# A third mask buffer, another order of the round, and rows finished a block earlier in a graph network with experts

## The edit

In the round of layer 1, the cell masks get a third pair of buffers (in the space of `src_t` and `dst_f`, which are loaded again if the branch for left-over edges is taken); units 0, 1, 2, 3 use buffers 0, 1, 2, 1, and what each waits for is set anew. The prefix sums of chunks 3 to 5 come one batch earlier on TensorE and ScalarE, and so does the second product. The pair sums of the marks are made for all chunks, behind the rank of the round before, and the first chunk uses them as the others do. VectorE's list is put in another order: the second values before the first cell masks, the window's sums and the next marks before the masks of unit 1. In layer 2 the rows of a block are normalised in the same turn in which its moments are made, ahead of the next block's sums; transposes and routing go from three blocks behind to two, the groups are posted a block earlier, and the last two groups have 6 and 3 blocks where they had 5 and 4. The schedule of the tiles is made with a third axis where it was a loop over experts, the first two tiles are loaded ahead of the loop, and the norms of the weights are taken earlier. The diff, cut to its core:

```diff
@@ -90,7 +90,7 @@
 NT = 106
 assert NT >= (2 * N + NE * (P - 1)) // P and N + P <= REGION
 EPS_LN = 1e-5
-SIZES = (8, 8, 8, 8, 8, 5, 4)
+SIZES = (8, 8, 8, 8, 8, 6, 3)
 FIRSTS = tuple(sum(SIZES[:g]) for g in range(len(SIZES)))
...
@@ -98,7 +98,7 @@
 NOWHERE = 1 << 20
 W13_DMAS, W2_DMAS = 72, 27
 W3_FIRST = PARTS * NBLK * D // 2 - KC * NE * HP
-POSTS = {8 * g + 11: g for g in range(5)} | {NB - 2: 5, NB + 1: 6}
+POSTS = {8 * g + 10: g for g in range(5)} | {NB - 2: 5, NB + 1: 6}
 W3_KEPT, W2_KEPT = 481, 3
...
@@ -170,8 +170,13 @@
         rows = shared[:, 0:SLOTS * JT * D].bitcast(F16).rearrange("p (s j d) -> p s j d", s=SLOTS, j=JT)


-        cell_hot = [[shared[:, (2 * r + q) * hot_cols:(2 * r + q + 1) * hot_cols].bitcast(BF16).rearrange("p (g n t) -> p g n t", g=CELLS, t=2)
-                     for q in range(2)] for r in range(2)]
+        def cell_pairs(flat):
+            return flat.bitcast(BF16).rearrange("p (g n t) -> p g n t", g=CELLS, t=2)
+
+        cell_hot = [[cell_pairs(shared[:, (2 * r + q) * hot_cols:(2 * r + q + 1) * hot_cols]) for q in range(2)] for r in range(2)]
+        cell_hot.append([cell_pairs(of[:, 0:hot_cols]) for of in (src_t.bitcast(F32), dst_f)])
+        HOT = (0, 1, 2, 1)
+        CELLS_BY = (4 - BATCHES, 2, 8 - BATCHES, 6)
         slot_hot = [shared[:, 4 * hot_cols + j * third_cols:4 * hot_cols + (j + 1) * third_cols].bitcast(BF16).rearrange("p (g n t) -> p g n t", g=THIRD // 2, t=2)
...
@@ -690,14 +700,17 @@
                 sp.dma_start(w2_rows(c), w2_src[:, c]).then_inc(w2_loaded, 16)
             sp.wait_ge(fill_ready, 1)
             fill(sp, 0)
+            sp.wait_ge(sched_ready, 1)
+            first_rows = [sp.value_load(sched_i[0:1, 1, r:r + 1], min_val=0, max_val=NE * REGION - P) for r in range(2)]
             wait_rows_stored(sp)
             for g, size in enumerate(SIZES):
                 sp.wait_ge(scattered[g], 32 * size)
-
-            sp.wait_ge(sched_ready, 1)
             sp.wait_ge(fills_landed, 16 * NE)
-            with sp.Fori(0, NT // 2, 1) as i:
+            for r in range(2):
+                sp.dma_start(xg[:, r], lists[bass.ds(first_rows[r], P), :]).then_inc(tile_loaded[r], 16)
+            with sp.Fori(0, NT // 2 - 1, 1) as k:
                 for r in range(2):
+                    i = k + 1
                     row = sp.value_load(sched_i[0:1, 1, bass.ds(2 * i + r, 1)], min_val=0, max_val=NE * REGION - P)
...
@@ -763,6 +776,12 @@

             root(1, rstd[:], tmp[:])
             act.wait_ge(weights_loaded, 16 * 5)
+            junk = xg.rearrange("p r d -> p (r d)")
+            for n, of in enumerate((gw[:, 0].rearrange("p k n -> p (k n)"), gw[:, 1].rearrange("p k n -> p (k n)"), b1col[:])):
+                nc.scalar.activation(junk[:, 0:of.shape[1]], of, ACT.Square, accum_out=squares_of_w[:, n:n + 1]).then_inc(weights_squared, 1)
+                act.wait_ge(weights_squared, n + 1)
+            act.wait_ge(norms_summed, 1)
+            nc.scalar.activation(norms_of_w[:], psNorms, ACT.Sqrt).then_inc(norms_rooted, 1)
             act.wait_ge(shifts_made, 1)

...
@@ -892,12 +904,12 @@
                         scale_agg(d - 1)
                     if q == 2 and not first:
                         cut_agg(d - 1, 1 - dr)
-                    if q == 4 and not first:
-                        keep_product(d - 1, 1 - dr, stores)
                     if q == 3 and slots_of_next:
                         keep_slots(d + 1, 1 - dr, first)
-                    if bucket and q < 5:
-                        for c in ((0,), (1,), (2,), (3, 4), (5,))[q]:
+                    if q == 3 and not first:
+                        keep_product(d - 1, 1 - dr, stores)
+                    if bucket and q < 4:
+                        for c in ((0,), (1,), (2, 3), (4, 5))[q]:
                             keep_prefix(d + 2, c)

...
@@ -965,16 +978,16 @@
                 nc.scalar.activation(prob[:, some], work[:, some], ACT.Exp).then_inc(exp_made, 1)

             for b in range(NB + 2):
-                if b < NB:
-                    norm(b)
+                if b >= 2:
+                    turned_t(b - 2)
+                    logits_of(b - 2)
                 if 1 <= b <= NB:
                     std(b - 1)
                     store_rows(b - 1)
-                if b >= 2:
-                    turned_t(b - 2)
-                    logits_of(b - 2)
                 if b in POSTS:
                     exps(POSTS[b])
+                if b < NB:
+                    norm(b)

...
@@ -1078,20 +1091,13 @@
                 nc.tensor.matmul(psPrefix[:, 0:CHUNK].rearrange("p (g t) s -> p g t s", t=2), less_upper[:],
                                  marks_buf[:, g:g + CHUNK // 2, 0:NB].rearrange("p g s t -> p g t s"), start=True, stop=True, skip_group_check=True)
                 if c == 0:
-                    for t in reversed(range(reach - 1)):
-                        nc.tensor.matmul(psPrefix[:, t + 1:reach], less_ones[:],
-                                         marks_buf[:, g + t // 2, 0:NB, t % 2].unsqueeze(1).to_broadcast([P, reach - 1 - t, NB]),
-                                         start=False, stop=True, skip_group_check=True)
-                else:
-
-                    if c == 1:
-                        pe.wait_ge(pairs_made, b + 1)
-                    for q in reversed(range((reach - 1) // 2)):
-                        nc.tensor.matmul(psPrefix[:, 2 * q + 2:reach], less_ones[:],
-                                         pair_marks[:, g + q, 0:NB].unsqueeze(1).to_broadcast([P, reach - 2 - 2 * q, NB]),
-                                         start=False, stop=True, skip_group_check=True)
-                    nc.tensor.matmul(psPrefix[:, 0:CHUNK].rearrange("p (g t) s -> p g t s", t=2)[:, :, 1], less_ones[:],
-                                     marks_buf[:, g:g + CHUNK // 2, 0:NB, 0], start=False, stop=True, skip_group_check=True)
+                    pe.wait_ge(pairs_made, b + 1)
+                for q in reversed(range((reach - 1) // 2)):
+                    nc.tensor.matmul(psPrefix[:, 2 * q + 2:reach], less_ones[:],
+                                     pair_marks[:, g + q, 0:NB].unsqueeze(1).to_broadcast([P, reach - 2 - 2 * q, NB]),
+                                     start=False, stop=True, skip_group_check=True)
+                nc.tensor.matmul(psPrefix[:, 0:CHUNK].rearrange("p (g t) s -> p g t s", t=2)[:, :, 1], less_ones[:],
+                                 marks_buf[:, g:g + CHUNK // 2, 0:NB, 0], start=False, stop=True, skip_group_check=True)
                 carried = cap_row[:, 0:NB] if c == 0 else near[0:1, c - 1, CHUNK // 2, 0:NB, 0]
...
@@ -1115,7 +1121,7 @@
                 pe.wait_ge(cells_ready, n + 1)
                 for c in range(CELLS):
                     at = (q % 2) * CELLS + c
-                    mm = nc.tensor.matmul(ps_cell(r, c), cell_hot[q // 2 % 2][0][:, at // 2, :, at % 2], cell_hot[q // 2 % 2][1][:, at // 2, :, at % 2],
+                    mm = nc.tensor.matmul(ps_cell(r, c), cell_hot[HOT[q // 2]][0][:, at // 2, :, at % 2], cell_hot[HOT[q // 2]][1][:, at // 2, :, at % 2],
                                           start=True, stop=True, skip_group_check=True)
                 mm.then_inc(cells_counted, 1)
...
@@ -1163,17 +1169,17 @@
                         build(1 - dr, d + 1, 0)
                     if slots_of_next and 1 <= q <= 3:
                         to_slots(d + 1, q - 1)
-                    if bucket and q == 3:
-                        prefix(d + 2, 3)
+                    if bucket and q in (2, 3):
+                        prefix(d + 2, 2 * q - 2)
                     if first:
                         pe.wait_ge(parts_made, (q + 1) * CELLS)
                     aggregate(q, BATCHES * d + q, d, dr)
                     if q == 1 and not first:
                         turn_agg(d - 1, 1 - dr)
-                    if q == 3 and not first:
+                    if q == 2 and not first:
                         agg_times(d - 1, 1 - dr)
-                    if bucket and q < 5:
-                        prefix(d + 2, (0, 1, 2, 4, 5)[q])
+                    if bucket and q < 4:
+                        prefix(d + 2, (0, 1, 3, 5)[q])

             for c in range(CHUNKS):
...
@@ -1290,17 +1296,15 @@
                     if d == 0:
                         pe.wait_ge(parts2_made, 2 + max((q + 1) * CELLS, NB - 1))
                     aggregate(q, BATCHES * d + q, d, (d + 1) % 2, layer=1)
-                    if d >= 3 and q == 3:
-                        turn_t(d - 3)
-                    if q == 3 and d - 2 in POSTS:
-                        ranks(POSTS[d - 2])
-                if d >= 3:
-                    route(d - 3)
-            for b in range(NB - 3, NB):
+                    if d >= 2 and q == 0:
+                        turn_t(d - 2)
+                    if d >= 2 and q == 1:
+                        route(d - 2)
+                    if q == 3 and d - 1 in POSTS:
+                        ranks(POSTS[d - 1])
```

(105 more changed lines are left out.)

## The program it belongs to

```python
def _gnn(x, edge_index, W1, b1, W2, b2):        # x is layer-normalised
    src, dst, norm = _gcn_norm(edge_index, n)     # norm = dis[src] * dis[dst]
    def conv(z, W, b):
        h = z @ W
        msg = h[src] * norm[:, None]
        return segment_sum(msg, dst, num_segments=n) + b
    z = relu(conv(x, W1, b1))
    z = conv(z, W2, b2)
    return z / maximum(norm2(z), 1e-12)

def _ffn(x, router_w, w1, w2, w3):              # x is layer-normalised
    logits = x @ router_w.T
    topk_probs, topk_idx = top_k(softmax(logits), 2)   # then made to sum to 1
    h = silu(x @ w1[e].T) * (x @ w3[e].T)               # for each expert e
    return sum_over_chosen(gate[e] * (h @ w2[e].T))

x = x + _gnn(_layernorm(x), ...)
x = x + _ffn(_layernorm(x), ...)
```

## Where the time went without the edit

| what | before |
| --- | --- |
| time, median of 3 | 2969.51 us |
| profiled execution: its time, its span | 2964.16 us, 2961.9 us |
| mean granted clock of TensorE in it | 0.964 |
| TensorE matmul busy | 2681.4 us, 91% |
| VectorE busy | 1631.9 us, 55% |
| ScalarE busy | 961.7 us, 32% |
| chain that ended last | TensorE 71%, VectorE 13%, issue 9% |

### One profiled run, no edit

One profiled execution on the slowest core, in us unless ns is written; L12 is line 12 of the kernel. 1 busy time (PEld: TensorE's weight loads), 2 busy tenths in 40 slices (PEclk: granted clock), 3 DMA queues, 4 the chain that ended last, 5 costly groups with the idle time before them and its releaser, 6 DMA issues.

```text
span 2961.9 us, 68329 instructions
## 1 busy us (share of the span) xinstructions
PE 2681.4 (91%) x21969; PEld 2171.5 (73%) x21970; DVE 1631.9 (55%) x3515; ACT 961.7 (32%) x1869; POOL 262.5 (9%) x210
## 2 busy tenths in 40 slices
PE   3976999999999999999899999994999999999998
PEld 2874777777777777777798898884677777777776
DVE  9987777777777777777223323334233333333333
ACT  1545445455455444544211111111222222222221
POOL 0000000000000000000002012213111111111112
PEclk9996999999999999999999999997999999999999
DMA  3000111111112121111477677665122212211211
GB/s 118 0 0 26 72 73 72 72 71 73 73 70 75 73 74 73 70 73 71 142 207 215 185 233 216 206 198 188 27 32 32 32 32 32 32 31 32 32 31 25
DMA packets 188126, 251.15 MB, mean 85 GB/s; under 512 B 25235, under 2 KB 184194, under 8 KB 187574
## 3 DMA queue, kind: packets, MB, share of 16 engines
q1 hardware_dynamic: 160096, 216.84, 23.1%
q0 software_dynamic: 20352, 26.26, 5.1%
q10 hardware_dynamic: 7596, 6.94, 0.7%
HBM read 131.14 MB, written 119.46 MB: 85 GB/s over the span
## 4 chain that ended last, share of the span: by engine, by line
PE 71%; DVE 13%; issue 9%; DVEq 2%; ACT 2%; DMA 1%; SPq 0%; POOL 0%; POOLq 0%; ACTq 0%
PE ps L1136 27%; PE ps L1322 17%; PE ps L1339 10%; PE ps L1106 3%; PE ps L1118 3%; PE ps L1331 2%; PE ps L1096 2%; DVE late L1583 2%; DVE late L1572 2%; DVE late L1601 2%; PE ps L1090 2%; PE ps L1153 1%; PE ps L1078 1%; ACT tiles L821 1%; DVE w L1483 1%
## 5 line engine op out<-in xcount | busy, mean ns | idle before, releaser
L1136 PE MATMUL ps<-w 128*128 128x256 f16 x4802 | 601.6, 279 | 9.4 <-issue 9.4
L1136 PE MATMUL ps<-acc,w 128*128 128x256 f16 x4802 | 546.9, 275 | 21.3 <-DMA w<-cells 21.3
L1136 PEld LDWEIGHTS ps<-acc,w 128*128 128x128 f16 x4802 | 473.1, 99 | 79.3 <-DMA w<-cells 16.4
L1136 PEld LDWEIGHTS ps<-w 128*128 128x128 f16 x4802 | 464.2, 100 | 74.8 <-issue 16.7
L1322 PE MATMUL ps<-w,tiles 128*128 x1696 | 507.3, 452 | 2.9 <-DVE hid L2025 2.2
L1614 DVE TENSOR_TENSOR late<-late,w 128x1792 bf16<-128x1792 bf16 (+1 forms) x392 | 381.9, 986 | 183.2 <-PE ps L1118 175.8
L1322 PEld LDWEIGHTS ps<-w,tiles 128*128 128x128 f32 x1696 | 321.8, 190 | 155.9 <-issue 5.1
L859 ACT CAST w<-ps 128x896 f16<-128x896 f32 x343 | 309.7, 903 | 127.0 <-PE ps L1118 117.7
L821 ACT ACTIVATE tiles<-ps 128x392 bf16<-128x392 f32 x294 | 185.2, 630 | 328.4 <-PE ps L1096 328.3
L734 POOL DMA_INDIRECT expert_lists<-late,pos_i x98 | 96.9, 989 | 1969.0 <-DVE pos_i L1966 1941.2
L2025 DVE TENSOR_TENSOR hid<-hid,ps 128x684 f32<-128x684 f32 x106 | 91.9, 867 | 311.6 <-PE ps L1331 294.2
(11 more groups left out here) (254 smaller groups left out, 3065.8 us busy)
## 6 DMA issues: line engine op xcount, KB each, us to landing
cells<-w SPq DMA_DIRECT2D x343, 224.0 KB, 1.9
w<-cells SPq DMA_DIRECT2D x343, 224.0 KB, 3.3
tiles<-expert_lists SPq DMA_DIRECT2D x106, 130.0 KB, 2.0
w<-rest_rows SPq DMA_DIRECT2D x49, 128.0 KB, 2.1
acc<-in_x SPq DMA_DIRECT2D x1, 6144.0 KB
late<-in_x SPq DMA_DIRECT2D x48, 128.0 KB, 2.1
out_rows<-late ACTq DMA_DIRECT2D x48, 128.0 KB, 3.1
w<-in_w SPq DMA_DIRECT2D x23, 237.0 KB, 3.1
```

The source lines that it names most:

```text
L1136: mm = nc.tensor.matmul(psSum[dr], cells[q][:, c], of[:, part, q * CELLS + c], start=q == 0 and c == 0 and part == 0, stop=q == BATCHES - ...
```

## On the chip

Change in run time: -3.0%.

The kernel takes 2878.07 us after the change (median of 4 runs, 2876.09 to 2879.43), against 2967.82 us for the kernel before on the same chip (2962.52 to 2970.64): a ratio of 0.9699, with a 95% interval from 0.9682 to 0.9716. That is 90 us less. The profiled execution spans 2874.3 us.

What follows compares the result with a forecast made beforehand. The prediction took TensorE to bound both graph layers, with gains where it waits for VectorE or what VectorE holds up. It summed 66 + 10 + 33 + 4 = 113 us, giving 2857 us, range 2815 to 2905 us.

Steps and rivals of the forecast that it cites:

- the sum of 113 us: Whole kernel: predicted saving, 66 (layer 1 waits) + 10 (first chunk) + 33 (layer 2) + 4 (last group, norms).
- its largest step: Layer 1 rounds: a third mask buffer and earlier prefix sums take back 66 of 78.7 us of TensorE's waits.
- Layer 1, three waits of TensorE: Waits for slot masks 32.8, marks 23.9, cell masks 22.0 us, all ending one VectorE burst; 66 of 78.7 us return.
- the 3 us foreseen: Layer 1 round: prefix sums finished a step earlier let hits, sums and marks start some 3 us sooner.
- The pair sums: Layer 1, VectorE: they move behind the rank, off the way of the second cell masks, growing only by a fifth.
- the way to the other side: VectorE's burst stays; pair sums delay rounds 1.1 us, 47 cost 52; layer 2 turns serial, returns 30; 2991 us; slower 0.03.
- The first chunk: Layer 1, TensorE: six matmuls taking 0.65 us become four, saving 0.2 us in 47 rounds, 10 us.
- The clock of TensorE: TensorE's granted clock: the prediction gave it no term in its sum.
- Layer 2: Waits for cells (21.3 us) and normalised rows (18.0 us): earlier exponential and rows take back 33 of 39.3 us.
- Tail and start: Shorter last group and earlier norms: worth about 4 us, an estimate.

Runs made afterwards that it cites:

- run 46: No label: "that last run", then 46 rounds. That run: changed kernel with prefix chunks 3 to 5 and second product one batch later; 2927.75 us.

## Looking back

### Why the prediction was right, and where steps of it failed

The prediction was 2857 us, from 2815 to 2905 us, and faster; the kernel takes 2878.07 us. The direction and the range held, the sum of 113 us was 23 us too large, and its largest step failed. That the time lies well inside the range is in part luck: about 22 us of the gain came from TensorE's clock, which stood at nothing in the sum, and without them the kernel would have taken some 2900 us (an estimate from the rounds counted below).

**Layer 1, three waits of TensorE (66 of 78.7 us to come back): failed.** The waits fell by 15.4 us only, from 78.7 to 63.3 us, and the wait for slot masks not at all (32.8 and 33.5 us). The step took the waits as the ends of one burst that moves forward as a whole once a buffer is free. What the runs show is a loop through both engines, which sets the round. After the change VectorE works from the values to the first slot masks in one unbroken stretch of 13.4 us, and TensorE from the first slot sums to the last, which free the buffer of the values, in 9.35 us; together 22.75 us. In the kernel before, the loop ran through the mask buffer: 11.1 us from VectorE's cell masks to the slot sums (792.45 to 803.54 below), and 12.05 us from there to the next cell masks, at 815.59; together 23.15 us.

```profile
792.45 1.09 DVE L1614 TENSOR_TENSOR late<-late,w 128x1792 bf16<-128x1792 bf16 x1 [3.24 <-PE ps L1118]
...
799.65 1.08 DVE L1548 TENSOR_TENSOR w<-late,w 128x1800 bf16<-128x1800 bf16 x1
...
802.53 1.82 DVE L1601 TENSOR_TENSOR late<-late,w 128x1536 bf16<-128x1536 bf16 x2
...
803.54 0.76 PE L1106 MATMUL ps<-hid,late 128*128 128x100 bf16 x12 [0.74 <-DVE late L1601]
```

So the third buffer took one constraint out, and the next one, the buffer of the values, held. The marks do come 2.5 us sooner after the slot sums (9.35 + 7.44 = 16.79 us instead of 12.05 + 7.20 = 19.25), near the 3 us foreseen. But from the marks to the slot masks VectorE now takes 4.96 us (778.11 to 783.07 after the change) where it took 2.88 us (799.65 to 802.53): the pair sums and one more piece of cell masks, about 1 us each, stand there. What is left is 0.4 us a round, and over 46 rounds 18 us.

**The pair sums (off the way, and only a fifth longer): this is the part that failed most.** They went from behind the slot masks, where VectorE had time, to the end of the stretch in front of them. With the pair sums put back, made behind the slot masks and with six matmuls in the first chunk, the kernel takes 2825.0 us: the part costs 53 us. With TensorE's six matmuls alone put back and the sums still late, it takes 2871.42 us at an unchanged round of 22.75 us: 41 us (by the ratios to the kernel before, as the two ran on different chips) to 46 us (by the times) of the 53 are VectorE's 1.10 us in the loop. The prediction had this only as the way to the other side, 1.1 us a round and 52 us in all; it happened in about that size, beside gains that were larger.

The Trainium skill, in "VectorE: DVE Perf Modes", section "What auto-detection actually checks", says that the mode with two elements a cycle wants every tensor 16-bit and with steps of one. This case's trace agrees: the pair sums read the marks with a step of two and take 1.10 us for 900 elements, the cell masks with steps of one 1.08 us for 1792.

**The first chunk (10 us from four matmuls instead of six): failed.** The first chunk runs on TensorE while VectorE's stretch is under way (781.17 to 782.44 us, in the stretch of 770.67 to 784.08), outside TensorE's own part of the loop. With its six matmuls put back the undisturbed round was 22.75 us as with four, and the kernel no slower (2871.42 us).

**The clock of TensorE (nothing in the sum): missed.** By the starts of VectorE's taking of a block's sums, 46 rounds took 1100.5 us before (298.24 to 1398.77) and 1053.0 us after (298.35 to 1351.35): 23.92 and 22.89 us a round, 47 us in all, of which the shorter loop explains 18. The other 29 us are in rounds that are longer than the shortest, most of it in rounds in which TensorE ran at 1.2 instead of 2.4 GHz for a part. Two rounds of the kernel before that follow each other, cut where TensorE begins the six matmuls of the first chunk, in the view of windows (stretch, length, busy times by engine, and third from the end the mean granted clock):

```profile
801.00:824.15 23.15, 21.56 (x227) 17.49 (x226) 17.95 (x27) 11.83 (x20) 0.00 (x0) 1.00 0.20 75
824.15:849.00 24.85, 22.84 (x228) 18.35 (x227) 18.14 (x27) 11.82 (x20) 0.00 (x0) 0.93 0.19 70
```

Rounds above 24 us were 18 of 46 before and are 4 of 46 after; exactly these have a granted clock of 0.93, all others 1.00. Over the shortest round they add 29.0 us before and 6.5 us after, which is 22.5 of the 29 us; the other 6.6 us are in rounds at the full clock. The granted clock of layer 1 went from 0.97 to 0.99. What keeps the clock up was not settled. The sum of the waits alone does not decide it: with the prefix chunks and the second product put back one batch later, TensorE waited 115 us at the three places, and only 4 of its 46 rounds were above 24 us.

**Layer 2 (33 of 39.3 us): right in mechanism, slightly too large.** The stage is 28.0 us shorter. With the whole of layer 2 put back the kernel takes 2916.29 us, 38 us more, and layer 2 with the gap behind it 640.1 us instead of 599.9. The reason given was that the exponential of a group stood behind a transpose. Before, ScalarE first copied logits for which it waited on TensorE, then made the exponential (line 965), and VectorE waited for it:

```profile
1685.68 0.17 ACT L960 COPY hid<-ps 128x8 f32<-128x8 f32 x1 [4.56 <-PE ps L1275]
...
1687.45 0.22 DVE L1929 TENSOR_REDUCE red<-hid 128x8 f32<-128x64 f32 x1 [9.65 <-ACT hid L965]
```

Its place in the timeline after the change (VectorE asks, ScalarE, its table loaded, makes it, VectorE goes on, and takes the next block's sums):

```profile
1513.24 0.22 DVE L1929 TENSOR_TENSOR hid<-hid,red 128x64 f32<-128x64 f32 x1
...
1513.91 0.26 ACT L978 ACTIVATE hid<-hid 128x64 f32<-128x64 f32 x1
...
1514.20 0.22 DVE L1931 TENSOR_REDUCE red<-hid 128x8 f32<-128x64 f32 x1 [0.73 <-ACT hid L978]
...
1519.42 0.42 DVE L1877 TENSOR_TENSOR late<-w,ps 128x256 f32<-128x256 f32 x1 [0.46 <-PE ps L1142]
```

VectorE waits 0.73 us for it, where it waited 9.65 us before, and then still 0.46 us for TensorE's sums: the routing of a group is done before they are. The wait for cells left with it, 21.3 us before and 5.7 us after.

**Tail and start (4 us, an estimate): too small, and only the tail gave anything.** The gap between the last aggregation and the first expert is 8.8 us shorter. The start, where the earlier norms lie, is not shorter (272.2 us, 271.3 before). The chain that ended last shows what ends it now; before and after, start and duration:

```profile
2065.44 8.50 DMA expert_lists<-late,pos_i
```
```profile
1971.24 18.25 DMA expert_lists<-tiles
```

Before, the last rows scattered to the lists ended the gap; after, with 6 scatters in the last group instead of 8, it is the filling of the lists' ends. With the order of layer 2 and its group sizes put back and the rest of the change left in, the gap is 50.5 us again, so the gain comes from these two; they were not put back apart from each other.

**The main cause, outright.** The 90 us are 49.7 us of layer 1, 28.0 us of layer 2 and 8.8 us behind it, and little else. The last two come from the new order in which layer 2 finishes its rows, with the new group sizes. In layer 1 the round fell from 23.15 to 22.75 us (18 us), and fewer rounds ran at half clock (22.5 us). The third buffer and the earlier chunks only work together, with the pair sums where the change put them: with the third buffer alone taken away the kernel takes 2979.07 us, with only the chunks and the second product put back one batch later 2927.75 us, and in that last run 46 rounds take 1107.0 us, no less than the 1100.5 us of the kernel before. With the pair sums put back the rest of the change is worth 141 us (2966.18 us for the kernel before in that comparison, to 2825.0); the pair sums took 53 of them away.

The Trainium skill, in "Perfetto Trace Analysis", section "Identifying the Most-Contended Engine", says to optimize the engine with the highest occupancy first, and to judge TensorE by the share of its peak that it reaches and by its weight loads, not by the busy time of its matmuls. By the weight loads VectorE comes first in layer 1 after the change, with 877.62 us against 843.60 us of weight loads, and this agrees with the runs: two matmuls fewer in the first chunk did not shorten the round, and 1.1 us less in VectorE's stretch gained 41 to 46 us. But it counted because it stood in the loop: behind the slot masks, where VectorE is idle for 3.44 us of the round, the same pair sums delay nothing.

### What to carry to other kernels

When two engines hand work back and forth once a round, add up the round as a loop, from a buffer's release to the same release one round later, before a wait is counted as gain: the wait is what is left over, and it comes back under another name when the next constraint takes over. An instruction that is moved off one engine's way must be put where its own engine stands idle; here a piece of 1.1 us cost 41 to 46 us over 46 rounds in one place, and in another, a few microseconds further on in the same list, where VectorE stood idle anyway, it delayed nothing. A gain that arrives has to be checked for its cause as well: nearly half of layer 1's came with fewer half-clock rounds and not from the step that had forecast it. Parts of a change that lean on each other have to be undone one by one to see that one of them costs.

### What the hardware showed that I had not expected

TensorE's half-clock rounds came and went with small shifts in the order of the round. The granted clock over layer 1's rounds was 0.97 before, 0.99 after, 0.95 with two mask buffers and 1.00 with the pair sums put back, and a round with such a part was in most cases 1 to 2 us longer than the shortest of its kernel. What decides it was left open.
